# Degrees of four row blocks in two halves, and three products begun on half their rows, in a normalised-adjacency layer

## The chip, the cores and the metric

One core of a Trainium2 chip runs the whole kernel. The metric is device time in microseconds (us): the median of several executions, lower is better.

## The reference

`x` is 8192x128, `adj` 8192x8192, both float32 and dense in memory; `weight` is 128x128.

```python
degree = jnp.sum(adj, axis=1)
d_is = degree ** (-0.5)
normalized_adj = d_is[:, None] * adj * d_is[None, :]
support = x @ weight
out = normalized_adj @ support
return _layernorm(x + out, axis=-1)
```

`adj` is not symmetric in its values. A block of columns k can be multiplied only when `d_is` of the rows of block k is known, so when that whole row block has been read and added up.

## The kernel before

`adj` is cut into 16 by 16 chunks of 512x512 numbers (1 MB each). Step k (0 to 15) multiplies the 16 chunks of column block k, one product for each row block i, in an order `ROWS[k]` that `rows_of` (L63) writes out by rule. A product is four matmuls, one for each quarter b of 128 rows of block k: the stationary operand is a quarter of `scaled` (x times `d_is`), the moving one 128x512 numbers of the chunk (`multiply`, L778). In float32 each of them shows as two matmuls in the trace, so a product is eight. Ten row blocks are "rotating": their products use two PSUM banks in turn (`prod`), and VectorE adds each to `out_acc` in SBUF (`fold`, L890); a bank is free again when that is done. Six (`RESIDENT`) gather in banks of their own for the whole run (`resident`), and need no fold. Some products of steps 5 to 15 are "split" (`SPLITS`, L43): ScalarE writes the high part of a half chunk (`hi`, L699), VectorE the low part (`cell_lo`, L920), and TensorE does three fast fp32r matmuls for each quarter in place of two slow ones (L812 to L816).

The degree of row block r comes from two sides. For column blocks near the diagonal, the chunks that are loaded for products anyway are added up by VectorE (`pair_sum`, `quad_sum`, `row_acc`, L861 to L882) and turned by four small matmuls (`prepare`, L747), after product 13 of step r-1. Chunks (r, j) with j from r to r + `NEAR[r]` are "kept": loaded in step r-1 and held until step j. For the columns further right, ScalarE adds up "far pieces" (L677): second loads of the same numbers in row layout, `adj_far`, 1 MB each, with 4, 2 or 1 chunks wide groups. For row 0 the first `EXTRA` far chunks are loaded in the other layout and added by VectorE. Then `finish_degree` (L924) on VectorE reduces the pieces and adds both sides, GpSimd raises to -1/2 (L656), and ScalarE scales the 512 rows of x, four instructions (L687, `scale_rows`). TensorE waits for all four before the first product of step r. Product, pieces and sums are all on engines whose order of work is fixed in the program.

SyncE (SP) issues all loads in one order, sorted by due times that are written by hand (`due`, L129: a far piece is due so many products before the next step, by `PIECE_DUE` and `PIECE_STEP`; a kept chunk by `KEPT_DUE` and `KEPT_STEP`). They land in 18 cells of SBUF of 1 MB, of which three are taken out of use (`RETIRED`) from product (10, 11) on and hold high parts. A load waits until the cell's last user is done. The order of VectorE and ScalarE is made by a planner (`plan`, L227) that replays the work with fixed costs.

## Time and profile before

| what | before |
|---|---|
| median of 3 runs | 967.17 us (964.41 to 967.55) |
| the profiled execution | 965.74 us |
| its span, first to last instruction | 963.8 us |
| TensorE busy | 865.5 us (90%) |
| VectorE busy | 776.9 us (81%) |
| ScalarE busy | 393.4 us (41%) |
| DMA | 368.68 MB, mean 383 GB/s |
| mean granted TensorE clock | 0.990 |

A busy TensorE is not TensorE at its peak, as the ends of its matmuls are modelled; the starts of one product and the next tell how long a product takes. Shares are means over steps with different limits, so the stages have to be read one by one.

### The profile page before, as it was taken

The numbers are of one execution on the slowest core, as the hardware profiler recorded it, in microseconds if no ns is written. First come the engines' busy times: TensorE is split into PE (matmuls) and PEld (weight loads), VectorE is DVE, ScalarE is ACT, GpSimd is POOL, SyncE is SP. The second block draws the span as 40 slices with busy tenths as digits, with TensorE's granted clock in tenths as the row PEclk, the third lists the DMA queues.
The fourth block names the chain that finished last, engine by engine and source line by source line (L and its number), as shares of the span: only waits on it lengthen the run. The fifth ranks groups of instructions, "written<-read, shape, count | busy, mean of one in ns | idle before, by whom it ended". The sixth has DMA issues, their size and how long they took to land. (4 is left out here: it accounts for less than half of the span.)

```text
span 963.8 us, 8726 instructions
## 1 busy us (share of the span) xinstructions
PE 865.5 (90%) x2668; PEld 486.4 (50%) x2668; DVE 776.9 (81%) x1111; ACT 393.4 (41%) x550; POOL 53.2 (6%) x39
## 2 busy tenths in 40 slices
PE   0086897898798999999999999999999999999997
PEld 0033343343343444555545555656666666867765
DVE  4657478677777797989799899998998888979884
ACT  2231431432332213250435434646556254466742
POOL 0000000000000000000000000000000000012121
PEclk9999998999999999999999999999999999999999
DMA  9999999999999999999999999998999998499951
GB/s 370 422 422 421 421 420 422 421 421 421 413 390 423 421 409 420 422 420 422 419 422 414 423 412 410 389 401 325 401 409 394 373 338 298 185 423 351 351 217 47
DMA packets 54333, 368.68 MB, mean 383 GB/s; under 512 B 6032, under 2 KB 6416, under 8 KB 10384
## 3 DMA queue, kind: packets, MB, share of 16 engines
q1 hardware_dynamic: 54288, 368.14, 94.2%
q8 instruction: 21, 0.34, 0.1%
q14 instruction: 24, 0.20, 0.1%
HBM read 363.92 MB, written 4.19 MB: 382 GB/s over the span
## 5 line engine op out<-in xcount | busy, mean ns | idle before, releaser
L784 PE MATMUL prod<-cell,scaled 128*128 128x512 f32 x816 | 367.2, 600 | 23.1 <-DMA cell<-adj_t 16.5
L677 ACT ACTIVATE cell<-cell 128x2048 f32<-128x2048 f32 (+2 forms) x116 | 156.1, 1346 | 319.1 <-DMA cell<-adj_far 319.1
L874 DVE TENSOR_TENSOR pair_sum<-cell 128x1024 f32<-128x1024 f32 x178 | 217.3, 1221 | 62.3 <-DMA cell<-adj_t 58.7
L784 PEld LDWEIGHTS prod<-cell,scaled 128*128 128x128 f32 x816 | 155.9, 192 | 213.9 <-issue 188.9
L784 PE MATMUL resident<-cell,scaled 128*128 128x512 f32 x520 | 236.4, 601 | 19.2 <-DMA cell<-adj_t 18.9
L699 ACT ACTIVATE hi<-cell 128x1024 fp32r<-128x1024 f32 x130 | 132.3, 1053 | 140.3 <-DMA cell<-adj_t 66.5
L784 PEld LDWEIGHTS resident<-cell,scaled 128*128 128x128 f32 x520 | 97.8, 191 | 137.4 <-issue 107.4
L920 DVE TENSOR_TENSOR cell_lo<-cell,hi 128x1024 fp32r<-128x1024 f32 x130 | 155.2, 1218 | 5.6 <-ACT hi L699 5.5
L882 DVE TENSOR_TENSOR quad_sum<-pair_sum 128x512 f32<-128x512 f32 x162 | 112.2, 692 | 16.6
L900 DVE TENSOR_TENSOR out_acc<-prod,out_acc 128x512 f32<-128x512 f32 x130 | 88.9, 687 | 38.3 <-PE prod L784 24.8
L816 PE MATMUL prod<-cell_lo,s_hi 128*128 128x512 f32 x224 | 87.8, 392 | 0.0
L812 PE MATMUL prod<-hi,s_hi 128*128 128x512 f32 x164 | 74.5, 454 | 1.0 <-DVE out_acc L900 1.0
L656 POOL TENSOR_TENSOR d_is<-degree,minus_half 128x4 f32<-128x4 f32 x16 | 30.0, 1876 | 814.9 <-DVE degree L934 715.9
L814 PE MATMUL prod<-hi,s_lo 128*128 128x512 f32 x164 | 64.5, 393 | 0.0
L699 ACT ACTIVATE cell_lo<-cell 128x1024 fp32r<-128x1024 f32 x44 | 44.4, 1051 | 38.3 <-DMA cell<-adj_t 21.9
L753 PE MATMUL prod<-ones,row_parts 128*128 128x1 f32 x128 | 16.1, 246 | 45.7 <-DVE row_parts L861 45.7
L920 DVE TENSOR_TENSOR cell_lo<-cell,cell_lo 128x1024 fp32r<-128x1024 f32 x44 | 52.2, 1218 | 0.3 <-ACT cell_lo L699 0.3
L816 PE MATMUL resident<-cell_lo,s_hi 128*128 128x512 f32 x124 | 48.6, 392 | 0.0
L816 PEld LDWEIGHTS prod<-cell_lo,s_hi 128*128 128x128 f32 x224 | 42.0, 188 | 9.6
L812 PE MATMUL resident<-hi,s_hi 128*128 128x512 f32 x96 | 43.6, 454 | 0.0
L753 PEld LDWEIGHTS prod<-ones,row_parts 128*128 128x128 f32 x128 | 17.5, 200 | 51.3 <-issue 51.0
L812 PEld LDWEIGHTS prod<-hi,s_hi 128*128 128x128 f32 x164 | 30.8, 188 | 13.8 <-issue 5.7
(51 smaller groups left out, 575.5 us busy)
## 6 DMA issues: line engine op xcount, KB each, us to landing
cell<-adj_t SPq DMA_DIRECT2D x261, 1024.0 KB, 10.9
cell<-adj_far SPq DMA_DIRECT2D x78, 1024.0 KB, 11.8
xs<-x_k SPq DMA_DIRECT2D x16, 256.0 KB, 8.8
cell<-x_n SPq DMA_DIRECT2D x4, 1024.0 KB, 8.4
out<-cell SPq DMA_DIRECT2D x15, 256.0 KB, 2.7
out<-cell SPq DMA_DIRECT2D x2, 128.0 KB, 1.7
w_sb<-weight SPq DMA_DIRECT2D x1, 64.0 KB, 1.8
```

The lines of the kernel that those rows point to most:

```text
L656: nc.gpsimd.tensor_tensor(d_is[:, r, :], degree[:, :], minus_half[:, :], ALU.pow)\
L677: nc.scalar.activation(part, part, ACT.Copy, accum_out=far_parts[:, first_b + n, group:group + 1])\
L699: nc.scalar.activation(hi(HALF_AT[k, pos, h][1]), chunk[:, h * H:h * H + H, :], ACT.Copy).then_inc(hi_ready, 1)
L753: ins = nc.tensor.matmul(deg_ps(r)[:, b:b + 1], row_parts[:, r % 2, b * P:(b + 1) * P], ones[:, :], start=True, stop=True)
L784: ins = nc.tensor.matmul(target, scaled[:, k % 2, b, :], chunk[:, b, :], start=begin and b == 0, stop=end and b == B - 1)
L812: nc.tensor.matmul(target, s_hi[:, k % 2, b, :], hi(at)[:, c, :], start=begin and b == 0, stop=False)
L814: nc.tensor.matmul(target, s_lo[:, k % 2, b, :], hi(at)[:, c, :], start=False, stop=False)
L816: ins = nc.tensor.matmul(target, s_hi[:, k % 2, b, :], lo_in(k, pos)[:, b, :], start=False, stop=end and b == B - 1)
L874: nc.vector.tensor_tensor(pair_sum[:, :, :], chunk[:, 0:2, :], chunk[:, 2:4, :], ALU.add).then_inc(pair_done, 1)
L882: nc.vector.tensor_tensor(row_acc(r) if first else quad_sum[:, :], pair_sum[:, 0, :], pair_sum[:, 1, :], ALU.add).then_inc(quad_done, 1)
L900: nc.vector.tensor_tensor(acc, prod[:, bank, :], acc, ALU.add).then_inc(chunk_folded, 1)
L920: nc.vector.tensor_tensor(lo_in(k, pos)[:, h * H:h * H + H, :], chunk[:, h * H:h * H + H, :], hi(at).bitcast(F32), ALU.subtract)\
```

## The change

Rows 3 to 6 (`HALVED`) get their degrees in two halves of 256 rows. Their far pieces are sorted so that those with the first two quarters come first, and the pieces of the second half get due times of their own, close to the start of the step. `finish_degree`, the power on GpSimd and `scale_rows` run once for each half; VectorE first copies the four small matmuls' result out of PSUM (`near_sum`), which frees the bank. When the first half is scaled, TensorE runs the first two quarters of the step's first three products (`begin_products`), waits for the second half, and then does their other two quarters and the rest. In these steps two rotating products come first, then a resident one, then all other rotating ones, and the resident ones last. A step's count of matmuls is the same.

Beside this: `EXTRA` 5 to 7, `NEAR` one less for rows 5 and 8, `RETIRED` 3 to 4, other due times for kept chunks and pieces, `STORE_LAG` 8 to 9, and 84 split products in place of 87: two fewer in step 5 and one fewer in step 8. The core of the diff:

```diff
-NEAR = (5, 3, 3, 3, 2, 4, 3, 3, 2, 3, 1, 1, 1, 2, 1, 0)
-RETIRED = 3
+NEAR = (5, 3, 3, 3, 2, 3, 3, 3, 1, 3, 1, 1, 1, 2, 1, 0)
+RETIRED = 4
...
-KEPT_DUE, KEPT_STEP = 6, 0
-PIECE_DUE, PIECE_STEP = 12, 1.1
+KEPT_DUE, KEPT_STEP = 7, 0.75
+PIECE_DUE, PIECE_STEP = 12, 1.2
...
-EXTRA = 5
+EXTRA = 7
+HALVED = (3, 4, 5, 6)
+BEGUN = 3
+HALF_DUE, HALF_STEP = 0, 0.7
...
-STORE_LAG = 8
+STORE_LAG = 9
...
-SPLITS = {5: 4, 6: 3, 7: 5, 8: 6, 9: 8, 10: 9, 11: 9, 12: 8, 13: 14, 14: 13, 15: 8}
+SPLITS = {5: 2, 6: 3, 7: 5, 8: 5, 9: 8, 10: 9, 11: 9, 12: 8, 13: 14, 14: 13, 15: 8}
...
+    if k in HALVED:
+        first = [i for i in there + rest if i not in RESIDENT][:ROTATING]
+        first += [i for i in there + rest if i in RESIDENT][:BEGUN - ROTATING]
+        left = [i for i in there + rest if i not in first]
+        return first + [i for i in left if i not in RESIDENT] + [i for i in left if i in RESIDENT]
...
+def second_half(r, piece):
+
+    return r in HALVED and piece[2] >= B // H
...
-    return pieces
+    return sorted(pieces, key=lambda piece: second_half(r, piece))
...
+        first = [S * (r - 1) + PIECE_DUE - PIECE_STEP * (HALF_FAR[r] - n) for n in range(HALF_FAR[r])]
+        rest = len(FAR[r]) - HALF_FAR[r]
+        for at in first + [S * r + HALF_DUE - HALF_STEP * (rest - n) for n in range(rest)]:
...
-            def scale_rows(r):
+            def scale_rows(r, part):
                 act.wait_ge(xs_loaded, 16 * (r + 1))
-                act.wait_ge(d_is_ready, r + 1)
+                act.wait_ge(d_is_ready, PARTS_BEFORE[r] + part + 1)
...
-                for b in range(B):
+                for b in range(B)[blocks_of(r, part)]:
...
+            def begin_products(k):
+
+                pe.wait_ge(scaled_ready, B * k + B // H)
+                for pos in range(BEGUN):
...
+                    wait_loaded(pe, load_of(k, pos))
+                    for b in range(B // H):
+                        nc.tensor.matmul(target, scaled[:, k % 2, b, :], chunk_in(k, pos)[:, b, :],
+                                         start=b == 0 and not is_resident(k, pos), stop=False)
...
             def multiply(k, pos, target, begin, end):
                 chunk = chunk_in(k, pos)
                 wait_loaded(pe, load_of(k, pos))
-                for b in range(B):
+                for b in range(B // H if k in HALVED and pos < BEGUN else 0, B):
...
                 if pos == 0:
+                    if k in HALVED:
+                        begin_products(k)
                     pe.wait_ge(scaled_ready, B * (k + 1))
...
+                near = deg_ps(r)
+                if r in HALVED:
+                    near = near_sum[:, :]
+                    if part == 0:
+                        nc.vector.tensor_copy(near_sum[:, :], deg_ps(r)).then_inc(near_copied, 1)
+                    dve.wait_ge(near_copied, HALVED.index(r) + 1)
...
-                    ins = nc.vector.tensor_tensor(degree[:, :], deg_ps(r), far_sum[:, :],
+                    ins = nc.vector.tensor_tensor(degree[:, some], near[:, some], far_sum[:, some],
                                                   ALU.add)
```

The change moves instructions at three places that matter below; each is shown before and after, with the line numbers of its own version.

SP's loads at the end of step 2, before (`adj_far` is a far piece, here of row 3; `adj_t` a chunk):

```order
L609 DMA cell3<-adj_t 128x2048
L613 DMA cell14<-adj_far 128x2048
L609 DMA cell17<-adj_t 128x2048
L613 DMA cell2<-adj_far 128x2048
L609 DMA cell16<-adj_t 128x2048
L613 DMA cell14<-adj_far 128x2048
L609 DMA cell1<-adj_t 128x2048
```

The same place after the change:

```order
L663 DMA cell12<-adj_t 128x2048
L667 DMA cell15<-adj_far 128x2048
L663 DMA cell17<-adj_t 128x2048
L667 DMA cell16<-adj_far 128x2048
L667 DMA cell11<-adj_far 128x2048
L667 DMA cell15<-adj_far 128x2048
L667 DMA cell8<-adj_far 128x2048
L663 DMA cell12<-adj_t 128x2048
```

The last chunk of step 2 (the last `adj_t` of the first list, the `cell17` of the second) was behind all far pieces of row 3, and is now ahead of the four of the second half.

ScalarE on the last pieces of row 3 and its scaling, before:

```order
L677 ACTIVATE cell2,far_parts<-cell2 128x2048
L699 ACTIVATE hi1<-cell11 128x1024
L677 ACTIVATE cell14,far_parts<-cell14 128x512 x4
L687 ACTIVATE scaled<-xs,d_is 128x128 x4
L677 ACTIVATE cell14,far_parts<-cell14 128x2048
```

After:

```order
L733 ACTIVATE cell15,far_parts<-cell15 128x512 x4
L757 ACTIVATE hi1<-cell1 128x1024
L733 ACTIVATE cell16,far_parts<-cell16 128x2048
L743 ACTIVATE scaled<-xs,d_is 128x128 x2
L733 ACTIVATE cell11,far_parts<-cell11 128x2048
L733 ACTIVATE cell15,far_parts<-cell15 128x2048
L733 ACTIVATE cell8,far_parts<-cell8 128x2048
L743 ACTIVATE scaled<-xs,d_is 128x128 x2
```

The narrow piece (four instructions of 128x512) was the last of the row and now ends the first half; the first scaling stands behind one piece of the second half, the second behind the last one.

TensorE at the start of step 3, before (the semaphores that a row waits for are in brackets):

```order
L784 MATMUL resident<-cell1,scaled 128x512 [waits cell_loaded1]
L784 MATMUL resident<-cell1,scaled 128x512 x3
L784 MATMUL resident<-cell0,scaled 128x512 [waits cell_loaded0,scaled_ready]
L784 MATMUL resident<-cell0,scaled 128x512 x3
L784 MATMUL prod<-cell13,scaled 128x512 [waits cell_loaded13,chunk_folded]
L784 MATMUL prod<-cell13,scaled 128x512 x3
```

After:

```order
L856 MATMUL resident<-cell17,scaled 128x512 [waits cell_loaded17]
L856 MATMUL resident<-cell17,scaled 128x512 x3
L847 MATMUL prod<-cell7,scaled 128x512 [waits cell_loaded7,chunk_folded,scaled_ready]
L847 MATMUL prod<-cell7,scaled 128x512
L847 MATMUL prod<-cell13,scaled 128x512 [waits cell_loaded13,degree_ready]
L847 MATMUL prod<-cell13,scaled 128x512
L847 MATMUL resident<-cell2,scaled 128x512 [waits cell_loaded2]
L847 MATMUL resident<-cell2,scaled 128x512
L856 MATMUL prod<-cell7,scaled 128x512 [waits cell_loaded7,chunk_folded,scaled_ready]
L856 MATMUL prod<-cell7,scaled 128x512
```

Six matmuls (two quarters of three products) now stand between the two waits for `scaled_ready`.

## Rows read from the trace of the kernel before

**Rows 1.** The page: span, busy us by engine, GB/s in 40 slices of 24.1 us.

```profile
span 963.8 us, 8726 instructions
...
PE 865.5 (90%) x2668; PEld 486.4 (50%) x2668; DVE 776.9 (81%) x1111; ACT 393.4 (41%) x550; POOL 53.2 (6%) x39
...
GB/s 370 422 422 421 421 420 422 421 421 421 413 390 423 421 409 420 422 420 422 419 422 414 423 412 410 389 401 325 401 409 394 373 338 298 185 423 351 351 217 47
```

**Rows 2.** Waits of TensorE, 324 to 842 us: total us, times, longest.

```profile
PE prod L784 <- DVE out_acc L900: 1.8, 1, 1.8
...
PE prod L784 <- ACT scaled L687: 0.8, 3, 0.3
```

**Rows 3.** Timeline of TensorE, steps 2 to 5: start, us, idle before in brackets.

```profile
195.18 17.43 PE L784 MATMUL prod<-cell,scaled 128*128 128x512 f32 x40
...
232.37 5.17 PE L784 MATMUL prod<-cell,scaled 128*128 128x512 f32 x8 [2.58 <-DMA cell<-adj_t]
...
257.77 3.70 PE L784 MATMUL resident<-cell,scaled 128*128 128x512 f32 x8 [1.26 <-DMA cell<-adj_t]
261.79 3.70 PE L784 MATMUL resident<-cell,scaled 128*128 128x512 f32 x8 [0.31 <-ACT scaled L687]
...
379.91 7.13 PE L784 MATMUL prod<-cell,scaled 128*128 128x512 f32 x16 [0.22 <-ACT scaled L687]
```

**Rows 4.** The chain that ended last, one row: start, us, four small matmuls.

```profile
586.67 0.79 PE prod L753 x8
```

**Rows 5.** Windows of 5, 20 and 53 us: busy us by engine, clock, DMA share, GB/s.

```profile
275.00:280.00 5.00, 5.00 (x13) 2.17 (x12) 3.28 (x5) 2.00 (x2) 0.00 (x0) 1.00 0.88 323
280.00:285.00 5.00, 5.00 (x13) 2.20 (x12) 3.36 (x5) 2.00 (x2) 0.00 (x0) 1.00 0.96 356
340.00:360.00 20.00, 20.00 (x48) 8.93 (x47) 18.51 (x25) 4.01 (x4) 0.00 (x0) 1.00 1.00 403
434.00:487.00 53.00, 53.00 (x147) 26.94 (x146) 44.60 (x57) 18.10 (x27) 1.96 (x1) 1.00 1.01 421
```

**Rows 6.** Timelines of ScalarE, VectorE and GpSimd at the end of row 3's degree.

```profile
250.32 1.91 ACT L677 ACTIVATE cell<-cell 128x2048 f32<-128x2048 f32 x1 [2.97 <-DMA cell<-adj_far]
...
255.28 0.63 ACT L677 ACTIVATE cell<-cell 128x512 f32<-128x512 f32 x1 [2.01 <-DMA cell<-adj_far]
...
260.45 1.28 ACT L687 ACTIVATE scaled<-xs,d_is 128x128 f32<-128x128 f32 x4 [2.61 <-issue]
...
257.87 0.17 DVE L927 TENSOR_REDUCE far_sum<-far_parts 128x4 f32<-128x12 f32 x1 [0.81 <-ACT cell L677]
258.17 0.16 DVE L934 TENSOR_TENSOR degree<-prod,far_sum 128x4 f32<-128x4 f32 x1
...
258.41 1.96 POOL L656 TENSOR_TENSOR d_is<-degree,minus_half 128x4 f32<-128x4 f32 x1 [64.64 <-DVE degree L934]
```

**Rows 7.** Timeline of ScalarE: last far pieces of rows 4, 5, 7; a first high part.

```profile
317.10 0.63 ACT L677 ACTIVATE cell<-cell 128x512 f32<-128x512 f32 x1 [2.96 <-DMA cell<-adj_far]
...
372.66 1.06 ACT L677 ACTIVATE cell<-cell 128x1024 f32<-128x1024 f32 x1 [2.78 <-DMA cell<-adj_far]
...
480.30 0.63 ACT L677 ACTIVATE cell<-cell 128x512 f32<-128x512 f32 x1 [2.97 <-DMA cell<-adj_far]
...
539.06 2.01 ACT L699 ACTIVATE hi<-cell 128x1024 fp32r<-128x1024 f32 x2 [2.41 <-DMA cell<-adj_t]
```

**Rows 8.** Timeline of SP in step 3: start, us, issues.

```profile
265.52 0.33 SPq L613 DMA_DIRECT2D cell<-adj_far  x1
268.95 0.33 SPq L609 DMA_DIRECT2D cell<-adj_t  x1
```

**Rows 9.** Groups of GpSimd by form, the 128x2 one: busy us, mean ns, idle before.

```profile
L663 POOL TENSOR_TENSOR rstd<-var_eps,minus_half 128x2 f32<-128x2 f32 x2 | 1.4, 697 | 4.2 <-DVE var_eps L961 2.3 <-ACT cell L718 1.9
```

**Rows 10.** Timeline of TensorE in step 6: a split product, and the next.

```profile
470.08 0.39 PE L814 MATMUL prod<-hi,s_lo 128*128 128x512 f32 x1
...
472.62 3.59 PE L784 MATMUL prod<-cell,scaled 128*128 128x512 f32 x8
```

More of the change, by code:

```diff
@@ L42 @@
 FIRST_SPLIT = 5
-SPLITS = {5: 4, 6: 3, 7: 5, 8: 6, 9: 8, 10: 9, 11: 9, 12: 8, 13: 14, 14: 13, 15: 8}
-SPLIT_AT = {k: [2 + 14 * n // count for n in range(count)] for k, count in SPLITS.items()}
+SPLITS = {5: 2, 6: 3, 7: 5, 8: 5, 9: 8, 10: 9, 11: 9, 12: 8, 13: 14, 14: 13, 15: 8}
+SPLIT_FROM = {k: BEGUN if k in HALVED else 2 for k in SPLITS}
+SPLIT_AT = {k: [SPLIT_FROM[k] + (S - SPLIT_FROM[k]) * n // count for n in range(count)]
+            for k, count in SPLITS.items()}
 ACC_HALVES = 6
@@ L113, in far_pieces @@
         first, group = first + blocks, group + 1
-    return pieces
+    return sorted(pieces, key=lambda piece: second_half(r, piece))
 FAR = [far_pieces(r) for r in range(S)]
+HALF_FAR = [sum(not second_half(r, piece) for piece in FAR[r]) for r in range(S)]
 FAR_BEFORE = [sum(len(pieces) for pieces in FAR[:r]) for r in range(S + 1)]
@@ L120, with blocks_of @@
 SUMMED = [sum(piece[4] for piece in PIECES[:z]) for z in range(len(PIECES) + 1)]
+PARTS_OF = [H if r in HALVED else 1 for r in range(S)]
+PARTS_BEFORE = [sum(PARTS_OF[:r]) for r in range(S + 1)]
+assert all(FAR[r][HALF_FAR[r]:] for r in HALVED)
+def blocks_of(r, part):
+    return slice(part * B // PARTS_OF[r], (part + 1) * B // PARTS_OF[r])
 GROUPS = [max([piece[4] + 1 for piece in pieces], default=0) for pieces in FAR]
@@ L247, in plan @@
         if load[0] == "xs":
-            task(load, "SP", 0.25, [("scale", load[1] - 1)] if load[1] else [])
+            task(load, "SP", 0.25, [scaled_all(load[1] - 1)] if load[1] else [])
         if load[0] == "x":
@@ L313, in plan @@
         load = ("kept", ROWS[k][pos], k) if is_kept(k, pos) else ("stream", k, pos)
-        begin = [load, ("scale", k)]
+        begin = [load, scaled_all(k)]
         if not is_resident(k, pos) and k != LAST:
             begin += bank_free("fold", LAST if k == BOTH else k, pos)
+        if k in HALVED and pos == 0:
+            for n in range(BEGUN):
+                first = ("kept", ROWS[k][n], k) if is_kept(k, n) else ("stream", k, n)
+                bank = [] if is_resident(k, n) else bank_free("fold", k, n)
+                pe.append(task(("begun", k, n), "PE", 1.735, [first, ("scale", k, 0)] + bank))
         at = float(PRODUCT_AT[k, pos])
@@ L338, in plan @@
         else:
-            done = pe.append(task(("chunk", k, pos), "PE", 3.47, begin)) or ("chunk", k, pos)
+            done = ("chunk", k, pos)
+            pe.append(task(done, "PE", 1.735 if k in HALVED and pos < BEGUN else 3.47, begin))
         task(("free", *load), "none", 0.0, [done] + ([("pair", *load)] if ("pair", *load) in tasks
@@ L464, in gnn_layernorm @@
         far_sum = sb("far_sum", [P, B])
+        near_sum = sb("near_sum", [P, B])
         degree = sb("degree", [P, B])
```

72 lines of the change are left out of this document (48 added, 24 removed).

## The prediction

> **What bounds the kernel now.** I read the page first. TensorE is busy for 90% of the span, and the loads run at 420 to 423 GB/s in most slices up to about 590 us, then below [rows 1]. So there are two limits, and the question is where one hands over to the other. The waits of TensorE from 324 to 842 us answer for the second part: 1.8 us for one fold and 0.8 us for three scalings are its largest, out of 518 us [rows 2]. From step 4 on, TensorE works without a break, and a microsecond that it saves or loses there is a microsecond of the result, as long as the loads keep up. Up to step 4 the reader should see the other limit in TensorE's timeline: products of step 2 wait for chunks, the last one too, and step 3 begins at 261.79 after a wait for the scaling, though step 2 began at 195.18 [rows 3]. A product takes 3.43 us (five in 17.2, [rows 3]), the four small matmuls of the degree 0.8 [rows 4], so a step is 16 x 3.43 + 0.8 = 55.7 us; step 2 took 66.6. The loads set that: 1.049 MB at 421 GB/s [rows 5] is 2.49 us, longer than a chunk's share when nine far pieces are loaded in a step beside its chunks.
>
> I count the loads on SP's queue in MB (x blocks as a quarter). The end of row r's far pieces before, then first half and second half after:
> row 3: 100.00; 96.00 and 101.00. Row 4: 124.25; 120.25 and 125.25. Row 5: 146.50; 143.50 and 147.50. Row 6: 167.75; 164.75 and 168.75. Row 7: 189.00 both. Row 8: 210.25 both. The last chunk of step 2 is load 101 before and 97 after, that of step 3 125.25 and 121.25.
> The traced landings of loads 100, 124.25, 146.5 and 189 are 255.28, 317.10, 372.66 and 480.30 [rows 6, 7]. Without a gap, 89 loads take 221.6 us; they took 225.0. Most of the 3.4 us missing lies where the rate falls: 1.2 and 0.8 us in 275 to 285, 0.9 in 340 to 360 [rows 5]. In 265 to 276 SP issues one load each 3.43 us, which is one product of step 3 [rows 8]: the cells of the kept chunks come free only as step 3's first products run, and the stream runs dry behind them.
>
> **The change, part by part.**
> *Chunks earlier, pieces later.* Step 2's chunks now land ahead of TensorE: load 97 at 255.28 - 3 x 2.49 = 247.8, its product's turn at 195.18 + 15 x 3.43 + 0.8 = 247.4. So step 2 ends at about 251.1, not 261.5.
> *Row 3.* The first half's scaling stands on ScalarE behind piece 98, which lands at 250.3; with 2.0 for its sum and 0.6 for two scalings (1.28 for four, [rows 6]) TensorE can begin at 253.0. Three half products, 5.15 us, end at 258.2. The second half lands at 255.28 + 2.49 = 257.8. From a landing to the scaled rows it was 261.73 - 255.28 = 6.45 [rows 6], with a narrow piece of 2.56; now the last piece is a wide one of 2.0, and the scaling half. The power on 256 rows is unknown: 1.96 if it costs as much as on 512 [rows 6], 0.70 if it costs as the 128x2 power of L663 [rows 9]. The chain is then 4.1 to 5.3; I take 4.4, near the row of the same shape. So the second half is ready at 262.2, 0.4 later than step 3 began before, but with 5.15 us done.
> *The wait in between.* TensorE idles 4.0 us behind the begun products. After an idle of 2.58 us one product took 5.17, after 1.26 us 3.70 [rows 3]: I read the 1.5 us as the lower of the clock's two levels, and charge them behind each idle that is as long. Behind VectorE's second wait stand chunk sums of the next step and no fold that is due, since the last products before are resident ones; behind ScalarE's second scaling stand row 4's pieces, which wait for the second reduction in any case; GpSimd has nothing else to do, and SP waits for none of the three.
> *Row 4.* Rest of step 3: 55.7 - 5.15 = 50.5; 262.2 + 50.5 + 1.5 = 314.2, begun to 319.3. The cells of step 3's first chunks come free up to 5.15 us earlier, so I take the stream without gaps: load 125.25 at 257.8 + 24.25 x 2.49 = 318.2, ready at 322.6. Idle 3.3, clock 1.5.
> *Row 5.* 322.6 + 50.5 + 1.5 = 374.6, begun to 379.8. Load 147.5 at 318.2 + 55.4 = 373.6, ready at about 378.3: no wait. Before, step 5 began at 379.91 [rows 3] and would have these half products done at 385.06. Gain 5.3.
> *Step 5 has two splits fewer.* A split product takes 12 x (472.62 - 470.08) / 11 = 2.77 [rows 10], so each one dropped costs 0.66. Step 5 ends at 379.8 + 50.5 - 1.3 = 429.0 (before: 379.9 + 55.7 - 2.6 = 433.0).
> *Rows 6 and 7.* Row 6's first scaling stands behind all its pieces: load 168.75 at 426.5, pieces added by 428.8, scaled at 429.4. Begun to 434.6, no wait, three splits: step 6 ends at 434.6 + 50.5 - 2.0 = 483.1 (before 486.7). Load 189 at 476.9, and row 7 keeps its chain of 6.45: ready at 483.4. Gain 3.3.
> *Step 8.* Its scaling stood behind two high parts of load 212.25, landed at 539.06 [rows 7]; after the change behind one. That load now comes at 476.9 + 23.25 x 2.49 = 534.8, ready at 537.1, 5.2 earlier than the 542.3 of before (539.06, two high parts in 2.01, four scalings in 1.28); TensorE is at most 3.3 early, so nothing is lost. One split fewer: 0.66. The gain that is left is 2.6 us.
> *Costed at nothing.* The copy to `near_sum` and four more reduce, add and power: 0.16 to 0.17 us each on VectorE [rows 6], in the idle in front of a scaling; in the chain above where they lie on it. Two loads more in all (`EXTRA`, `NEAR`), both counted in behind row 9: the rate has fallen to 325 to 401 GB/s by then [rows 1], so the stream has room; without it, 5.0 us. One more retired cell: a load of steps 10 to 15 is issued six or more products ahead of its use, 16 us, against 5 for a load that finds an empty queue (estimate: two loads); with no such lead, one product per load. The new order of row 0's sums and of kept chunks: the same 16 loads end row 0, and the stream sets steps 1 to 3 behind it; without that cover the two sums more on VectorE, 2.6 us each. `STORE_LAG`: the stores wait for results, not results for stores.
> *Sum.* 965.74 - 2.6 = 963.1 against the profiled execution. That ran 1.4 below the median, so 964.6 for the median of 967.17.
>
> *A rule beside it.* In 434 to 487 TensorE is busy for 53.00 of 53.00 us, its weight loads for 26.94 [rows 5]. I take it as full, since each product starts where the last ends. The Trainium skill, Perfetto Trace Analysis, section Identifying the Most-Contended Engine, calls matmul busy time a poor measure and judges by the share of weight loads. By it TensorE is half idle, the three splits cost nothing, and the sum is -4.6, 962.6. The trace speaks against it here: the starts leave no room.
>
> **Rivals.**
> *The stream stays as it was.* If the gaps have another cause than step 3's first products, load 189 lands at 480.3 as before, row 7 is ready at 486.7, and TensorE, early at 484.4, waits there. Of 3.3 nothing but 0.4 (one high part less) is left at step 8, minus the split: +0.3, 967.5. For it: row 7's count is unchanged. Against it: the issues of [rows 8] keep step with the products. It would show as an idle at step 7, with lower clock behind it.
> The Trainium skill, TensorE: Matmul & The Clock Gate, section Loop structure matters more than you think, warns of waits between bursts of matmuls, which is what begun products make. This case bears it out by [rows 3], and it would come to the same end: idles and clock eat the gain.
> *Folds come late: slower.* Of steps 3 to 6 the rotating products now stand eight in a row (positions 3 to 10) with two banks; before at most five were between resident ones. A fold must come within one product, 3.43 us. One chunk sum (about 2.6) and a fold (0.7) just fit. Where VectorE has a low part too, or waits for a chunk, TensorE waits as it did once for 1.8 us [rows 2]. Two such waits eat the gain; one in each of the four steps makes 7.2 - 2.6 = +4.6, 971.8. Against it: VectorE is busy 44.60 of 53.00 [rows 5], and steps 3 and 4 have no low parts of their own.
> *More than that.* If the fold wait of 1.8 goes with the earlier chunks, -4.4, 962.8.
> *It does not halve.* The first scaling of row 6 stands behind all its pieces, so there halving gives nothing already; if that held in every row, the result would be that of the first rival, and it shares its chance.
>
> **How the numbers follow.** Forecast 0.47, stream as before 0.27, folds late 0.13, more 0.13. The single value is 964.6. The forecast's own range is 963.0 to 966.6 (power at either price, one clock loss more or less). Reaching to the second and fourth case and halfway to the third gives 961.5 to 969.2; what is left out is most of the folds case and a little below. A measurement here can tell about 0.3%, 2.9 us, from no change: faster is below 964.3. That takes the fourth case and nearly half of the first: 0.36. Slower, above 970.1: 0.12. Same: 0.52.
>
> **What would show it.** Right: step 2 without waits for chunks; two times six matmuls (six issues of a half product each) before 262 and 320 with an idle behind; step 5's own products from about 380; no fall of the rate in 275 to 285; steps 7 and 8 about 3 us earlier. Wrong: an idle at step 7, waits for `out_acc` in steps 3 to 6, waits for chunks in steps 10 to 15, or a TensorE that is 3 us ahead at step 8 and not at the end.

## The result and the profile after

The changed kernel takes 971.82 us in the median of 16 executions (966.32 to 977.91); the kernel before, measured beside it on the same chip, 965.65 us (964.18 to 970.19, 16 executions). The ratio is 1.0058 with a 95% interval of 1.0038 to 1.0078: **slower by 5.6 us**. The forecast was 964.6 against the 967.17 of the runs shown ahead, and its range ended at 969.2.

The page of the changed kernel, in the same lines as [rows 1]; its profiled execution took 969.34 us:

```profile
span 967.1 us, 8726 instructions
...
PE 875.6 (91%) x2656; PEld 487.1 (50%) x2656; DVE 771.0 (80%) x1117; ACT 388.2 (40%) x552; POOL 57.7 (6%) x43
...
GB/s 376 422 422 421 422 420 420 422 421 402 412 386 401 412 385 416 419 422 423 420 421 420 422 420 421 420 416 309 397 411 384 378 344 353 187 417 361 328 238 48
```

TensorE is busy 10 us longer though it has 12 matmuls fewer, and the rate, which before stood at 420 or above in most slices up to 590 us, falls to 385 to 412 in six slices between 217 and 362 us.

TensorE's timeline at the start of steps 3 to 5 (start, us, idle before in brackets), which answers to [rows 3]. L847 are the begun products, L856 all other plain ones:

```profile
252.72 3.70 PE L847 MATMUL prod<-cell,scaled 128*128 128x512 f32 x8 [1.41 <-ACT scaled L743]
...
262.62 6.54 PE L856 MATMUL prod<-cell,scaled 128*128 128x512 f32 x8 [4.48 <-ACT scaled L743]
...
278.54 20.87 PE L856 MATMUL prod<-cell,scaled 128*128 128x512 f32 x48 [0.79 <-DVE out_acc L974]
...
327.01 6.77 PE L856 MATMUL prod<-cell,scaled 128*128 128x512 f32 x8 [4.40 <-ACT scaled L743]
...
343.15 20.87 PE L856 MATMUL prod<-cell,scaled 128*128 128x512 f32 x48 [0.79 <-DVE out_acc L974]
...
381.91 3.60 PE L847 MATMUL prod<-cell,scaled 128*128 128x512 f32 x8
```

Two things are to be seen. Step 2's products no longer wait for chunks and step 3 is begun 9.1 us earlier than before (252.72 against 261.79). But twice TensorE then idles for 4.4 us behind the begun products, and the next eight matmuls take 6.54 and 6.77 us where eight take 3.60. Step 5, which was to be begun at 374.6, is begun at 381.91.

Windows of 5 us behind the two idles and later (busy us of PE, PEld, DVE, ACT and POOL, then granted clock, DMA share, GB/s), which answer to [rows 5]:

```profile
260.00:265.00 5.00, 2.38 (x3) 1.17 (x4) 4.69 (x7) 0.69 (x2) 1.69 (x1) 0.65 1.01 419
265.00:270.00 5.00, 5.00 (x9) 2.06 (x8) 1.85 (x4) 0.00 (x0) 0.00 (x0) 0.66 0.60 197
...
290.00:295.00 5.00, 5.00 (x13) 2.14 (x12) 4.68 (x6) 1.84 (x2) 0.00 (x0) 1.00 0.89 317
...
325.00:330.00 5.00, 2.99 (x4) 1.44 (x5) 4.44 (x6) 0.69 (x2) 1.18 (x1) 0.64 1.01 421
```

The granted clock is 0.64 to 0.66 in windows that hold an idle or follow it: part of each is at the lower of the two levels, 1.2 GHz in place of 2.4. The rate falls to 197 GB/s in 265 to 270 and to 317 in 290 to 295. SP's timeline, and its waits from 250 to 330 us (total, times, longest), show what it stands at:

```profile
251.35 15.89 SPq L663 DMA_DIRECT2D cell<-adj_t  x5
```

```profile
SPq L663 <- PE prod L856: 24.6, 5, 11.5
```

SP stands for up to 11.5 us at a load whose cell is held by a begun product; its second half, which frees the cell, comes only behind the idle, and at the low clock. The last pieces of row 4 (load 125.25 of the prediction's count) and of row 7 (load 189) land later than forecast. How much of that is the held cell and how much the low clock, e3 below tells apart. ScalarE and GpSimd there, which answer to [rows 6, 7, 9]:

```profile
321.91 1.91 ACT L733 ACTIVATE cell<-cell 128x2048 f32<-128x2048 f32 x1 [0.47 <-DMA cell<-adj_far]
...
326.27 0.69 ACT L743 ACTIVATE scaled<-xs,d_is 128x128 f32<-128x128 f32 x2 [2.35 <-issue]
...
484.35 0.63 ACT L733 ACTIVATE cell<-cell 128x512 f32<-128x512 f32 x1 [2.96 <-DMA cell<-adj_far]
```

```profile
324.48 1.71 POOL L712 TENSOR_TENSOR d_is<-degree,minus_half 128x2 f32<-128x2 f32 x1 [10.22 <-DVE degree L1017]
```

The first lands at 321.91, not 318.2, the second at 484.35, not 476.9, and the power on 256 rows costs 1.64 to 1.71 us, nearly the 1.96 of 512 rows and not the 0.70 of the row of the same shape (the last section shows why).

From 327 us on TensorE waits for no row's scaling any more in this trace. Its largest waits from 324 to 842 us (total, times, longest), beside [rows 2]:

```profile
PE prod L856 <- ACT scaled L743: 4.4, 1, 4.4
PE prod L884 <- DVE out_acc L974: 1.1, 1, 1.1
PE prod L856 <- DVE out_acc L974: 0.8, 1, 0.8
PE prod L884 <- DVE cell_lo L994: 0.3, 1, 0.3
```

The wait of 1.8 us for a fold that the kernel before had is gone; two others came in its place.

To compare many kernels I use one marker, the start of the four small matmuls of [rows 4], which stand after product 13 of a step. "Mark r" is that of row r, so it lies near the end of step r-1. All times are us; the last column is the time from mark 15 to the end of the span.

| trace | mark 3 | 4 | 5 | 6 | 8 | 10 | 15 | behind 15 |
|---|---|---|---|---|---|---|---|---|
| before | 251.4 | 313.2 | 371.8 | 425.5 | 534.1 | 637.7 | 842.6 | 121.2 |
| before again | 251.2 | 312.3 | 370.9 | 425.3 | 533.8 | 637.4 | 842.0 | 124.0 |
| the change | 243.2 | 309.5 | 374.2 | 429.1 | 537.1 | 641.8 | 846.2 | 120.9 |
| the change again | 244.0 | 308.7 | 372.9 | 427.8 | 536.1 | 640.7 | 845.0 | 121.6 |
| the change, third | 243.6 | 309.8 | 372.2 | 427.1 | 534.5 | 639.2 | 843.6 | 126.0 |
| e1 no halving | 253.1 | 314.8 | 373.4 | 432.5 | 539.1 | 643.2 | 847.5 | 123.3 |
| e2 halving only | 243.1 | 309.2 | 371.4 | 429.2 | 536.5 | 642.0 | 847.8 | 120.4 |
| e3 clock kept up | 243.1 | 306.6 | 367.8 | 423.6 | 533.0 | 638.2 | 842.6 | 126.7 |
| e7 and residents between | 243.1 | 306.6 | 367.9 | 423.6 | 533.0 | 638.1 | 842.6 | 122.6 |
| e8 rows 3, 4 only | 243.3 | 309.3 | 373.2 | 429.3 | 536.0 | 641.8 | 846.1 | 122.5 |
| e9 the same, clock kept up | 243.4 | 307.4 | 369.5 | 426.3 | 534.4 | 640.0 | 844.9 | 122.1 |
| e10 before with 84 splits | 251.2 | 312.5 | 371.1 | 425.6 | 535.0 | 639.6 | 844.1 | 120.5 |
| e14 the same again | 251.1 | 312.4 | 371.0 | 425.5 | 536.5 | 642.6 | 847.1 | 123.7 |

### The profile page after: what moved, and what is told of

Read it like the earlier page. It is cut to its first block, busy times and chain, and to the rows that moved or that the text cites. A ratio compares the mean times of both kernels' runs of the same rounds, so it can differ in the third digit from the quotient of the medians.

```text
span 967.1 us, 8726 instructions
## 1 busy us (share of the span) xinstructions
PE 875.6 (91%) x2656; PEld 487.1 (50%) x2656; DVE 771.0 (80%) x1117; ACT 388.2 (40%) x552; POOL 57.7 (6%) x43
## 4 chain that ended last, share of the span: by engine, by line
PE 47%; issue 3%; DVE 2%; DMA 1%; POOL 1%; ACT 1%; POOLq 0%; DVEq 0%; ACTq 0%
PE prod L856 14%; PE resident L856 11%; PE prod L884 5%; PE prod L886 5%; PE prod L888 5%; PE resident L884 2%; PE resident L886 2%; PE resident L888 2%; PE resident L826 1%; DMA cell<-adj_t 1%; POOL rstd L719 1%; PE prod L811 1%; DVE cell_lo L994 1%; DVE quad_sum L956 0%; ACT cell L776 0%
## 5 line engine op out<-in xcount | busy, mean ns | idle before, releaser
L856 PE MATMUL prod<-cell,scaled 128*128 128x512 f32 x776 | 355.4, 610 | 26.0 <-ACT scaled L743 12.8
L856 PEld LDWEIGHTS prod<-cell,scaled 128*128 128x128 f32 x776 | 150.7, 196 | 211.5 <-issue 187.9
L856 PE MATMUL resident<-cell,scaled 128*128 128x512 f32 x536 | 243.7, 603 | 8.1 <-DMA cell<-adj_t 8.1
L757 ACT ACTIVATE hi<-cell 128x1024 fp32r<-128x1024 f32 x118 | 120.7, 1053 | 147.5 <-DMA cell<-adj_t 66.4
L856 PEld LDWEIGHTS resident<-cell,scaled 128*128 128x128 f32 x536 | 102.2, 193 | 129.6 <-issue 116.5
L994 DVE TENSOR_TENSOR cell_lo<-cell,hi 128x1024 fp32r<-128x1024 f32 x118 | 141.0, 1217 | 3.9 <-ACT hi L757 3.9
L712 POOL TENSOR_TENSOR d_is<-degree,minus_half 128x4 f32<-128x4 f32 (+1 forms) x20 | 34.4, 1721 | 814.1 <-DVE degree L1017 717.4
L757 ACT ACTIVATE cell_lo<-cell 128x1024 fp32r<-128x1024 f32 x50 | 50.1, 1049 | 37.7 <-DMA cell<-adj_t 27.8
L994 DVE TENSOR_TENSOR cell_lo<-cell,cell_lo 128x1024 fp32r<-128x1024 f32 x50 | 59.5, 1217 | 0.6 <-ACT cell_lo L757 0.6
L888 PE MATMUL resident<-cell_lo,s_hi 128*128 128x512 f32 x108 | 42.3, 392 | 0.0
L935 DVE TENSOR_TENSOR row_acc_new<-row_acc_new,quad_sum 128x512 f32<-128x512 f32 x54 | 36.9, 684 | 0.0
```

What stands on the lines that cost most here:

```text
L757: nc.scalar.activation(hi(HALF_AT[k, pos, h][1]), chunk[:, h * H:h * H + H, :], ACT.Copy).then_inc(hi_ready, 1)
L856: ins = nc.tensor.matmul(target, scaled[:, k % 2, b, :], chunk[:, b, :], start=begin and b == 0, stop=end and b == B - 1)
L888: ins = nc.tensor.matmul(target, s_hi[:, k % 2, b, :], lo_in(k, pos)[:, b, :], start=False, stop=end and b == B - 1)
L935: ins = nc.vector.tensor_tensor(row_parts[:, r % 2, :] if last else row_acc(r), row_acc(r), quad_sum[:, :], ALU.add)
L994: nc.vector.tensor_tensor(lo_in(k, pos)[:, h * H:h * H + H, :], chunk[:, h * H:h * H + H, :], hi(at).bitcast(F32), ALU.subtract)\
```

## The experiments

My theory (A) was that the two idles, the low clock behind them and the cells that begun products hold make the loss, and that late folds add to it. The rivals were the folds alone, and the edits beside the halving.

**e1: no halving.** All other edits of the change stay.

```diff
-HALVED = (3, 4, 5, 6)
+HALVED = ()
```

> The change with no row halved: degrees whole, no begun products, all other edits kept (EXTRA, NEAR, RETIRED, due times, 84 splits). Theory A (the idle behind the begun products costs clock and frees cells late): no idle of 4 us at 258 and 322, granted clock back at about 0.990, and the time is that of before plus three splits at 0.66: 967 to 968.5 beside a before of 965.7. Theory B (the other edits cost it: loads, cells, splits): 970 or more, as the change.

Measured: 973.5 us, ratio 1.0079 (1.0049 to 1.0109). This is theory B's side: the other edits are no cheaper without the halving. Up to mark 5 the loss is 1.6 us; between marks 5 and 6 another 5.5 go, in step 5, of which 1.3 are the two dropped splits at the prediction's price. TensorE's timeline there:

```profile
404.13 5.17 PE L856 MATMUL prod<-cell,scaled 128*128 128x512 f32 x8 [2.56 <-DVE out_acc L974]
```

A fold comes 2.56 us late, and 1.5 us of clock follow. VectorE's timeline says why it is late:

```profile
398.14 1.22 DVE L948 TENSOR_TENSOR pair_sum<-cell 128x1024 f32<-128x1024 f32 x1
...
400.86 1.23 DVE L948 TENSOR_TENSOR pair_sum<-cell 128x1024 f32<-128x1024 f32 x1
...
403.39 1.28 DVE L974 TENSOR_TENSOR out_acc<-prod,out_acc 128x512 f32<-128x512 f32 x2
404.59 1.22 DVE L994 TENSOR_TENSOR cell_lo<-cell,hi 128x1024 fp32r<-128x1024 f32 x1
```

In the order that the planner has fixed, two chunk sums of 2.7 us each stand between a low part (up to 398.2) and the fold; they are longer than a product, so TensorE has no free bank when it gets there. The change also raises the planner's own costs of a degree (0.35 to 0.5 or 0.7) and of a power (1.5 to 1.9), which the list of its edits leaves out; e1 has them too. `EXTRA`, `NEAR`, the due times and these costs were not run alone.

**e2: halving only.** The numbers of before (`NEAR`, `EXTRA`, `RETIRED`, due times, `STORE_LAG`, 87 splits), with rows 3 to 6 halved.

```diff
+HALVED = (3, 4, 5, 6)
+BEGUN = 3
+HALF_DUE, HALF_STEP = 0, 0.7
```

> Before plus the halving alone: EXTRA, NEAR, RETIRED, due times of kept chunks and pieces, STORE_LAG and the 87 splits as before. Theory A: idles of 4 us or more behind the begun products of steps 3 and 4, products at half speed behind them, granted clock at or under 0.985, the time 968 to 971, with runs spread over several us. Theory B: the time of before or a few us under it, 962 to 966.

Measured: 972.21 us, ratio 1.0073 (1.0047 to 1.01). The halving alone costs as much as the whole change. The two idles are 4.49 and 3.69 us; in step 5 two folds and a low part come 1.1 to 1.5 us late, and 4.0 us go between marks 5 and 6. By the ratios the other edits cost 7.6 us alone, the halving 7.0, and both together 5.6: they do not add.

**e3: the clock kept up.** The change, with five matmuls on zeros (ten in the trace) behind the begun products of steps 3 and 4. They add nothing to the result.

```diff
+WARM = {3: 5, 4: 5}
...
+                for _ in range(WARM.get(k, 0)):
+                    nc.tensor.matmul(target, zeros[:, :], chunk_in(k, pos)[:, 0, :], start=False, stop=False)
```

> The change, with five matmuls of a zero stationary operand (they add zeros to the third begun product) behind the begun products of steps 3 and 4, in the time in which TensorE idles. Theory A: the first product behind the wait takes 3.6 us and not 6.5, the hole in the loads at 265 to 270 shrinks, row 4's second half is ready 2 to 4 us earlier, step 4's clock loss of 3.2 goes too: 964 to 967 in all, granted clock near 0.990, spread under 4 us. Theory B, or a fall of the clock that costs nothing: 970 to 972, as the change.

Measured: 970.09 us, ratio 1.0043 (1.0028 to 1.0059). TensorE's timeline at steps 3 to 5:

```profile
262.48 3.70 PE L861 MATMUL prod<-cell,scaled 128*128 128x512 f32 x8 [0.19 <-ACT scaled L746]
...
314.31 3.60 PE L850 MATMUL prod<-cell,scaled 128*128 128x512 f32 x8
...
323.75 3.70 PE L861 MATMUL prod<-cell,scaled 128*128 128x512 f32 x8
...
375.59 3.60 PE L850 MATMUL prod<-cell,scaled 128*128 128x512 f32 x8
```

No idle, no slow product, and the rate stays at 407 GB/s or above in all slices from 24 to 600 us. Steps 4 and 5 are begun at 314.31 and 375.59, within 1 us of the forecast's 314.2 and 374.6. Up to there this is the kernel that the prediction described, and mark 5 is 3.9 us ahead of before. But the lead shrinks to 1.9 at mark 6, 0.3 at mark 7, 1.2 at mark 8 and nothing at mark 15.

The begun products hold their cells here as well, and SP's longest wait for one is still 9.7 us (in the change 11.5):

```profile
SPq L665 <- PE prod L861: 32.5, 6, 9.7
```

ScalarE's rows on the last piece of row 4, the last of row 7 and the chunk ahead of step 8's scaling, and TensorE at the start of step 8:

```profile
318.67 1.91 ACT L736 ACTIVATE cell<-cell 128x2048 f32<-128x2048 f32 x1 [0.50 <-DMA cell<-adj_far]
...
480.10 0.63 ACT L736 ACTIVATE cell<-cell 128x512 f32<-128x512 f32 x1 [2.96 <-DMA cell<-adj_far]
...
538.98 1.06 ACT L760 ACTIVATE hi<-cell 128x1024 fp32r<-128x1024 f32 x1 [2.79 <-DMA cell<-adj_t]
```

```profile
541.25 3.70 PE L861 MATMUL prod<-cell,scaled 128*128 128x512 f32 x8 [0.38 <-ACT scaled L746]
```

Row 4's last piece lands 0.5 us behind the forecast, and 3.2 ahead of the change. So it was the low clock, by which the held cells come free late, that cost the change these loads, and not the holding alone. Behind row 4, though, no load that a scaling waits for is earlier than before by more than 0.2 us: row 7's last piece lands at 480.10 (before 480.30 [rows 7], forecast 476.9), and step 8's chunk at 538.98 (before 539.06 [rows 7], forecast 534.8). TensorE, which is ahead, waits for step 8's scaling. Step 8 begins 1.0 us earlier than in the kernel before (541.25 against 542.29), and that is the one high part less that ScalarE does ahead of it. So here the loads set how much of a lead gets past step 8, and not TensorE alone.

Between loads 125.25 and 189 the stream is 161.4 us long, where 63.75 x 2.49 = 158.7 would be without a gap. In the trace three loads of steps 4 to 6 land about 1 us late each, though SP had issued them 10.9 to 16.2 us before. So these gaps do not come from cells that are freed late; where they come from was not found.

**e4: the splits back.** The change with 87 splits.

```diff
-SPLITS = {5: 2, 6: 3, 7: 5, 8: 5, ...
+SPLITS = {5: 4, 6: 3, 7: 5, 8: 6, ...
```

> The change with the 87 splits of before (4 in step 5, 6 in step 8). If TensorE is the limit from step 4 on: 2.0 us less than the change, 969.8, in both theories. If VectorE or the loads are the limit there: no gain, or a loss by late folds in step 5.

Measured: 979.92 us, ratio 1.0149 (1.0125 to 1.0174): 8 us over the change, where three splits at 0.66 should have given 2. TensorE's timeline in step 5:

```profile
399.67 3.70 PE L856 MATMUL prod<-cell,scaled 128*128 128x512 f32 x8 [1.78 <-DVE out_acc L974]
...
413.96 0.50 PE L884 MATMUL prod<-hi,s_hi 128*128 128x512 f32 x1 [0.91 <-DVE out_acc L974]
...
427.51 0.70 PE L884 MATMUL resident<-hi,s_hi 128*128 128x512 f32 x1 [3.62 <-DVE cell_lo L994]
```

Two more splits in step 5 make VectorE late three times, 6.3 us in all. In that step VectorE has no room for them in the new order.

**e6: three retired cells, clock kept up.** As e3, with one number changed.

```diff
-RETIRED = 4
+RETIRED = 3
```

> As e3_keep_warm, but three retired cells as before instead of four. e3 reached the last steps level with before and lost 5.5 us in the tail, where low parts waited for late chunks. Theory A: the missing fifteenth cell makes these late; with it back the tail costs what it did before, 965 to 967 us, and the loads of steps 10 to 15 wait less for a product to free their cell. Rival: the tail has to do with the order of the planner, not with the cell: 969 to 971, as e3.

Measured: 969.62 us, ratio 1.0047 (1.0029 to 1.0064): level with e3, as the rival said. Its trace has 119.6 us behind mark 15, against 126.7, but is 4.0 later at mark 15.

**e7: residents between, clock kept up.** As e3, with two resident products of each halved step put back between the rotating ones.

```diff
-        return first + [i for i in left if i not in RESIDENT] + [i for i in left if i in RESIDENT]
+        held = [i for i in left if i in RESIDENT]
+        order = first + [i for i in left if i not in RESIDENT]
+        for n, i in enumerate(held[:-1 - TAIL]):
+            order.insert(BEGUN + 3 + 4 * n, i)
+        return order + held[-1 - TAIL:]
```

> As e3_keep_warm, but in steps 3 to 6 two of the resident products stand between the rotating ones again, after the first three products. Theory A: the fold waits of 0.8 to 1.1 us in steps 3 to 6 (four in e3, and the clock lost behind them) go: no waits for out_acc there, 966.5 to 968.5 us. Rival: VectorE is too full there in any order, the waits stay or move: 969.5 or more.

Measured: 968.63 us, ratio 1.003 (1.001 to 1.0049). The time lies between the two expectations, but the waits decide for the rival: they are the same four, with the same marks as e3 up to mark 15 to within 0.1 us.

```profile
275.59 3.70 PE L865 MATMUL prod<-cell,scaled 128*128 128x512 f32 x8 [0.79 <-DVE out_acc L983]
...
336.86 3.70 PE L865 MATMUL prod<-cell,scaled 128*128 128x512 f32 x8 [0.79 <-DVE out_acc L983]
...
393.20 3.70 PE L865 MATMUL prod<-cell,scaled 128*128 128x512 f32 x8 [0.88 <-DVE out_acc L983]
...
443.29 0.51 PE L893 MATMUL prod<-hi,s_hi 128*128 128x512 f32 x1 [1.09 <-DVE out_acc L983]
```

All four stand at positions 3 to 5 of their steps, and the first resident product that e7 puts back stands at position 6. So it does not take a row of eight rotating products to make these folds late; whether a resident product further ahead would take the waits away, e7 cannot show. Before the fold of 274.85 VectorE does three chunk sums in a row (8.0 us, from 266.87), in e7 as in the change.

**e8 and e9: rows 3 and 4 only, without and with the clock kept up.** Both with the numbers and the 87 splits of before; e9 adds the matmuls on zeros of e3 (the last line below).

```diff
-HALVED = (3, 4, 5, 6)
+HALVED = (3, 4)
...
+WARM = {3: 5, 4: 5}
```

> The constants and the 87 splits of before, halving of rows 3 and 4 alone. Theory A: the two idles of 4.4 us with the lower clock behind them and two fold waits of 0.8 stay, the fold and low waits of steps 5 and 6 (together 5 us in e2_halving_only) go: 967 to 970 us. Rival: the halves of rows 5 and 6 cost nothing by themselves, all is lost at the two idles: 971 to 973, as e2.

> As e8_halve_3_4, with five matmuls on zeros behind the begun products of steps 3 and 4. Theory A: no lower clock behind the begun products, the loads keep flowing, step 5 begins about 4 us earlier than before and nothing takes it back but folds: 962 to 965 us, faster than before and than the change. Rival: a TensorE that is 4 us earlier waits for loads or folds later in steps 5 to 9: 966 or more, with new waits there.

Measured: e8 971.88 us, ratio 1.0062 (1.0045 to 1.0079), as its rival; e9 968.31 us, ratio 1.0022 (1.0004 to 1.0039), as its rival too. The pair differs in nothing but the matmuls on zeros, so the clock at two idles, with what it does to the stream, is worth 3.6 us here (between the change and e3, which differ in the same way, 1.7). Where e8 has this row, e9 starts the same product at 324.91 and takes 3.70:

```profile
327.21 6.20 PE L856 MATMUL prod<-cell,scaled 128*128 128x512 f32 x8 [4.50 <-ACT scaled L743]
```

e9 is still no faster than before: at mark 5 it is 2.3 us ahead, but row 5's own pieces, not halved there, land no earlier (the last at 373.39, before at 372.66), and step 5 starts at 380.64 (before: 379.91).

**e10: before with 84 splits.** Nothing else.

```diff
-SPLITS = {5: 4, 6: 3, 7: 5, 8: 6, ...
+SPLITS = {5: 2, 6: 3, 7: 5, 8: 5, ...
```

> The kernel before with 84 splits, two fewer in step 5 and one fewer in step 8, nothing else. Theory A: a dropped split costs 0.66 us, the difference of a plain and a split product, and TensorE has no slack there: 967 to 969 us, 2 over before. Rival: the high and low parts that go free VectorE for folds (before waited 1.8 us for one): 966.5 or less.

Measured: 971.19 us, ratio 1.0051 (1.0037 to 1.0065): about 4.9 us, beyond both expectations, where the sum had 2.0. The trace, which is of its shortest execution (966.68), shows 1.5 at mark 15. Two more traces of the same kernel, e14 and e15:

> e10_before_84_splits once more, for a second trace: the first was of its shortest execution, 4.5 us under its median. Theory A: a longer execution loses it in the last two steps, where a low part waits for a late chunk: the marks up to step 15 stay within 1 us of e10, the stretch behind them is 124 us or more instead of 120.5. Rival: it is lost in steps 5 to 8, where VectorE is full and a fold comes late in some executions: the mark of step 15 is 2 us or more later, with waits for out_acc.

> The same kernel a third time, same expectations as e14_84_again: theory A at the end (stretch behind step 15's mark 124 us or more), rival in steps 5 to 8 (mark of step 15 at 846 or later).

They took 972.77 and 972.3 us. Neither expectation is right alone: mark 15 is at 847.1 and 845.8 (e10: 844.1), and 123.7 and 124.4 us follow (120.5). Part of the difference is at one fold, in e10 and then in e14:

```profile
475.50 3.70 PE L784 MATMUL prod<-cell,scaled 128*128 128x512 f32 x8 [1.95 <-DVE out_acc L900]
```

```profile
475.31 5.40 PE L784 MATMUL prod<-cell,scaled 128*128 128x512 f32 x8 [1.87 <-DVE out_acc L900]
```

The same idle of 1.9 us costs 1.7 us of clock more in one execution and nothing in the other.

**e11: e7 with 87 splits.** The edit of e4, made to e7.

```diff
-SPLITS = {5: 2, 6: 3, 7: 5, 8: 5, ...
+SPLITS = {5: 4, 6: 3, 7: 5, 8: 6, ...
```

> As e7_warm_residents_between with 87 splits (5: 4, 8: 6). In e4_splits_back, with eight rotating products in a row, the same three splits cost 8 us in place of giving 2. Theory A: that was the row of eight, where a fold that is late stops TensorE; with residents between, the splits give their 2 us: 965.5 to 967.6. Rival: VectorE has no room for two more splits in step 5 in any order: 970 or more, with waits for cell_lo or out_acc in steps 5 to 7.

Measured: 969.8 us, ratio 1.0039 (1.002 to 1.0059): between the two, with the rival's waits, 1.78, 1.42 and 1.87 us for folds in steps 5 and 6. The splits give nothing here either, and the 1.2 us over e7 lie within the two intervals, where e4 is 8 over the change; whether that is the order or the clock kept up was not separated.

**e12 and e13.** e12 is e2 with the zeros of e3 and the order of e7; e13 is e12 with a fourth begun product.

```diff
-BEGUN = 3
+BEGUN = 4
-WARM = {3: 5, 4: 5}
+WARM = {3: 3, 4: 3}
```

> e2_halving_only (all numbers of before, 87 splits, rows 3 to 6 halved) with the five matmuls on zeros and with residents between. Theory A: what is lost in e2 is the clock at the two idles (3 to 4 us, as between e8 and e9), and the late folds (3 to 4 us): 964 to 967. Rival: the other numbers (due times, EXTRA, NEAR) are needed for the halves to land in time: 968 or more, with waits for chunks or scalings in steps 3 to 6.

> As e12_old_numbers_warm_between, with four begun products (the fourth a resident one) and three matmuls on zeros in place of five. Theory A: a half product of 1.7 us of real work takes the place of matmuls that do nothing, twice: up to 3 us less than e12 where the second half sets the time. Rival: the fourth begun chunk has to land earlier, ahead of the second half's pieces, and holds one cell longer: no gain, or up to 3 us more than e12.

Measured: e12 970.35 us, ratio 1.0049 (1.0033 to 1.0064); e13 976.3 us, ratio 1.0108 (1.0088 to 1.0128). e12 comes out as its rival, but the waits that the old numbers leave for scalings in steps 4 and 6 are small (0.6 and 0.5 us); its folds are late by 0.8 to 1.4. e13 goes the way of its rival and loses 6 us on e12, twice what the rival allowed: a fourth begun chunk is itself waited for, 1.9 us each time, and in step 5 a low part is late by this:

```profile
420.54 0.77 PE L893 MATMUL prod<-hi,s_hi 128*128 128x512 f32 x1 [7.10 <-DVE cell_lo L1003]
```

**e16 and e17: the change twice more.**

> The changed kernel once more, for a second trace. Theory A: what differs between its executions is how long the clock stays low behind the two idles, and with it the stream: step 5's mark between 373 and 377, and the time moves with it. Rival: the first five marks agree within 1 us, and executions differ in the last two steps only.

> The changed kernel a third time, same expectations as e16_change_again: theory A at the marks of steps 4 and 5, rival in the last two steps.

They took 968.86 and 971.84 us. Mark 5 moves by 2 us between the three traces, as the eight matmuls behind the idles take 5.40 to 6.77 us; but the third, the earliest at mark 15, is the longest, with 126.0 us behind it. Neither expectation holds alone.

**e18: before once more.**

> The kernel before once more, for a second trace: how far do its own executions differ, and where? Theory A: marks of steps 3 to 15 within 0.5 us of the first trace, the stretch behind step 15's mark between 120 and 122. Rival: it differs by 3 us or more behind step 15's mark, as the changed kernels do; then that spread is no effect of the change.

It took 967.93 us, with marks within 0.9 us of the first trace and 124.0 us behind mark 15, 2.8 more. The rival nearly holds: a spread of that kind is there without the change.

**e19: the change with three retired cells** and `STORE_LAG` 8, as before.

```diff
-RETIRED = 4
+RETIRED = 3
...
-STORE_LAG = 9
+STORE_LAG = 8
```

> The changed kernel with three retired cells and STORE_LAG 8, as before. Theory A: with four retired, loads of the last two steps wait on SP for TensorE to free a cell (22.7 us in eight waits in the trace of the change, none of that size before), chunks come late in part of the executions; with three it gets 1 to 3 us faster, 969 to 971. Rival: the last two steps are set by something else: 971.5 to 973.

Measured: 973.11 us, ratio 1.0086 (1.0065 to 1.0106). The rival holds: the fourth retired cell costs nothing that can be seen.

No version beat the kernel before. The nearest are e9 and e7, at ratios of 1.0022 and 1.003.

## Why the prediction was wrong, point by point

*Up to step 3 it was right.* Step 2 without waits, begun at 252.72 (253.0 forecast), the second half of row 3 scaled at 262.62 (262.2), an idle of 4.48 us (4.0). Part of this is luck: the chain from landing to scaled rows took 5.1 us, not the 4.4 that was taken, and the landing was 0.3 earlier than forecast.

*The clock loss was mis-sized.* The term was 1.5 us behind each long idle, read from one idle of 2.58 us. Behind 4.4 us it was 6.54 - 3.60 = 2.9 and 6.77 - 3.60 = 3.2 us in the first trace and 1.8 to 3.1 in the other two. It also varies from one execution to the next: the 16 executions of the change ran at mean granted clocks of 0.977 to 0.989, the longest (977.4 and 977.9 us) at 0.977 and 0.979, the shortest (966.3) at 0.989. The Trainium skill, TensorE: Matmul & The Clock Gate, section Loop structure matters more than you think, warns of a loop nest that waits between matmuls; the trace agrees with it, at 0.64 to 0.66 behind each idle. The prediction named it and still priced the loss by shorter idles.

*"The stream without gaps" failed.* This is the step that decided. The prediction put the gaps down to step 3's first products, which free their cells late, and let them vanish: load 125.25 at 318.2, load 189 at 476.9. In the change they grew: 321.91 and 484.35. A begun product holds its cell until its second half, which ran at the low clock, so SP stood for 11.5 us; the clock was priced on TensorE and at nothing on the loads. Row 4's second half was scaled 4.4 us later than forecast: 3.7 from the landing, and 0.7 from the chain behind it, where the power costs 1.7 us in place of the row of the same shape. Step 5 was begun 7.3 us later than forecast: 4.4 of that, 1.7 of clock, 0.8 for a fold, and 0.4 left over. With the clock kept up (e3) step 5 is begun within 1 us of the forecast, so up to there it was the clock, with what it does to the loads. But load 189 still lands at 480.10, as before the change, and step 8 waits for its scaling. The gain was to come out of 3.4 us of gaps, and no run closed them.

*"A microsecond that it saves or loses there is a microsecond of the result" failed as well.* e3 and e7 show it: 3.9 us ahead at mark 5, level at mark 15, and 4.1 and 2.7 us longer in the median. By the starts of the matmuls in e3's trace and the first of before, 2.0 of the 3.9 us are the three dropped splits, as charged. The other 1.9 is idle time, net of the two fold waits of 1.8 and 1.0 us that the kernel before had: folds of 0.9 and 1.1 us in steps 5 and 6, costed at nothing, waits of 0.3 to 0.4 in steps 7 to 9, and many smaller ones. What comes on top of that behind mark 15 (126.7 us in e3's trace, 122.6 in e7's, against 121.2 and 124.0 in the two of before) was not traced to a cause. Alone, the dropped splits measured 4.9 us (e10), where TensorE's own price is 2.0; that VectorE's order moves with them, and TensorE waits on it, fits e10's fold waits but was not tested by itself. The Trainium skill's rule that stood beside the sum, Perfetto Trace Analysis, section Identifying the Most-Contended Engine, was taken by the share of weight loads alone, though the section names MFU (matmul work done, by what the peak rate could do) beside it. So taken it made the dropped splits free, and e10 is against it.

*The rivals.* The slower one named 971.8 us and the result is 971.82, but not by its mechanism. The number is luck. Its four waits of 1.8 us were 0.8, 0.8, 1.1 and smaller, and in e7 they stay where the row of rotating products is cut to three: the planner puts two or three chunk sums in front of these folds. The first rival, that the gaps have another cause and load 189 lands at 480.3, is what e3 and e7 show (480.10 and 480.12); the wait came at step 8 in place of step 7, and in the change itself TensorE is too late to meet it. The last, that the old wait of 1.8 us goes, came true and was outweighed.

*Costed at nothing and right, as far as it shows:* the retired cell (e19, and e6 beside e3). The other edits beside the halving cost 7.6 us together (e1), of which the splits alone are 4.9 (e10); the rest was not taken apart.

*What stays open.* How the 5.6 us divide is in part not shown. The three traces of the change have spans 2.9 us longer on average than the two of before (967.8 against 964.9), but the ratio says 5.6 us. Of the rest, no trace shows the place; the longer executions ran at a lower mean clock, which fits idles that cost more, but that was not traced. Behind mark 15 the traces of all kernels vary from 119.6 to 127.9 us, where a low part or a chunk comes late in the last two steps, and those of before by 2.8 us; what sets which it is was not found. Nor was it tried to change the planner's order of chunk sums and folds alone.

## What to carry to other kernels

Before counting a gain on one engine, ask whether the loads that it will wait for next land any earlier. Here TensorE was 3.9 us ahead once its clock was kept up. It gave that back to dropped splits and late folds, and could not have kept it past step 8, as the loads there came when they had always come. A gap in a stream of loads belongs to a cause only when a run that takes the cause away closes the gap. An idle that is moved to a place where the engine ran through costs its own length, the clock behind it and the loads that the slow products hold up, and the clock has to be priced from an idle of the same length. Where a second engine feeds the first in a fixed order, a gain on the first is only worth what the second can follow, so look first for its work between two hand-overs.

## What the runs showed of the hardware

An idle of TensorE of 3.5 to 4.5 us left the next eight matmuls at 5.4 to 6.8 us in place of 3.6, and how much it was differed between executions of the same kernel; an idle of 1.9 us cost 1.7 us in one execution and nothing in another. Matmuls on zeros in the idle took that away: 3.70 us behind 0.19 of idle.

GpSimd's power was not priced by its shape. On 128x4 numbers it takes either 1.01 or 1.86 to 1.96 us, in one and the same trace, and in the traces of before and of the change it takes the longer time just where VectorE has begun, and not ended, an instruction with two SBUF inputs. VectorE and GpSimd in the kernel before, first beside a low part, which reads two tiles of SBUF, then beside a sum that reads PSUM and one tile of SBUF:

```profile
862.95 1.22 DVE L920 TENSOR_TENSOR cell_lo<-cell,hi 128x1024 fp32r<-128x1024 f32 x1
...
884.70 0.69 DVE L905 TENSOR_TENSOR row_acc_new<-prod,out_acc 128x512 f32<-128x512 f32 x1
```

```profile
863.13 1.91 POOL L663 TENSOR_TENSOR rstd<-var_eps,minus_half 128x4 f32<-128x4 f32 x1 [17.34 <-DVE var_eps L961]
...
884.80 1.01 POOL L663 TENSOR_TENSOR rstd<-var_eps,minus_half 128x4 f32<-128x4 f32 x1 [6.06 <-DVE var_eps L961]
```

In the change the second half of row 4 has the chunk sum of two SBUF tiles in front of its power:

```profile
324.24 0.16 DVE L1017 TENSOR_TENSOR degree<-near_sum,far_sum 128x2 f32<-128x2 f32 x1
324.40 1.23 DVE L948 TENSOR_TENSOR pair_sum<-cell 128x1024 f32<-128x1024 f32 x1
```

The power ends at 324.48 + 1.71 = 326.19, which is 0.56 behind the end of that sum at 325.63; the other three halves of rows 3 and 4 end 0.55 to 0.56 behind theirs. So it waits for the sum and then takes 0.6. This fits the Trainium skill, SBUF — State Buffer, section SBUF: two separate sides, by which a VectorE instruction with two SBUF inputs and a GpSimd one that reads SBUF exclude each other for a whole instruction. The 0.70 of [rows 9] was from a place where VectorE read PSUM or stood still. A sum that is put behind the power would give each half about 1 us (estimate from 1.7 and 0.70); this was not tried.
